# Constant products on TensorE ahead of the first loads, and a reordered first pass, in a four-layer graph network

## The edit

TensorE gets three products of a constant tile (`warm`, filled by VectorE) ahead of its wait for the identity matrix, and one of half the width after the second group of transposes; their results go to a bank that is written anew later. In the first pass the products of a graph's adjacency wait for each group's eviction singly, GpSimd does the first graph's rms ahead of the 24-wide power of the degrees (`scales`), VectorE instead of GpSimd adds the second graph's squares, and two of `project0`'s four parts move ahead of `spread_rms(1)`. Two groups of transposes of pair 1 stand at the head of pass 1, not eight.

```diff
@@ -107,6 +107,7 @@
         unit = sb("unit", [P, 2 * NB])
         spare = sb("spare", [1, 8])
         table = sb("table", [P, 1])
+        warm = sb("warm", [P, NODES])
 
         def const(name, rows=P):
             a, w = cols[name]
@@ -257,6 +258,7 @@
         sp_act = sem("sp_act")
         fus_exp = sem("fus_exp")
 
+        warm_sb = sem("warm_sb")
         ones_sb = sem("ones_sb")
         setup_dve = sem("setup_dve")
         rowsum_sb = sem("rowsum_sb")
@@ -325,7 +327,7 @@
         L0_LOADS = 4
         LOADS = 7 + 3 * NG
         SETUP = 8
-        EARLY = (NB, NB)
+        EARLY = (2, 0)
         block = ctx.enter_context(nc.Block())
 
         def take_wait(n):
@@ -436,6 +438,14 @@
         def _(pe):
             mm = nc.tensor.matmul
             tp = nc.tensor.transpose
+
+            def keep_busy(n, width=NODES):
+
+                for _ in range(n):
+                    mm(bank[7][:, 0:width], warm[:, 0:P], warm[:, 0:width], start=True, stop=True)
+
+            pe.wait_ge(warm_sb, 1)
+            keep_busy(3)
             pe.wait_ge(ident_in, 16)
 
             def body(t, h, q, one, two_):
@@ -481,8 +491,11 @@
 
                 def neighbours0(s, j):
 
+                    if first:
+                        pe.wait_ge(adjT_sb, 4 * s + j + 1)
+                    elif j == 0:
+                        pe.wait_ge(adjT_sb, 4 * a(s))
                     if j == 0:
-                        pe.wait_ge(adjT_sb, 4 * a(s))
                         pe.wait_ge(x_in[q][s], 16 * h + 16)
                         if s == 0 and two_:
                             pe.wait_ge(yT_sb, c(1))
@@ -658,6 +671,8 @@
                 if first:
                     for j in range(NB):
                         transpose_adjacency(0, j)
+                        if j == 1:
+                            keep_busy(1, NODES // 2)
                     for j in range(NB):
                         neighbours0(0, j)
                     self0(0)
@@ -666,6 +681,7 @@
                     for k in range(HB):
                         hidden(0, k)
                     degrees()
+                    pe.wait_ge(adjT_sb, 2 * NB)
                     for j in range(NB):
                         neighbours0(1, j)
                     self0(1)
@@ -758,7 +774,14 @@
                     for s in range(2):
                         last = tp(bank[5][0:GI, s * D:(s + 1) * D], vgT[:, s, :, :].rearrange("p g i -> p (g i)"), ident)
                     last.then_inc(vg_ps, 1)
-                if one:
+                if first:
+                    project0(0, 0)
+                    project0(0, 1)
+                    sum_squares(1)
+                    project0(0, 2)
+                    project0(0, 3)
+                    spread_rms(1)
+                elif one:
                     project0(0, 0)
                     sum_squares(1)
                     project0(0, 1)
@@ -769,7 +792,7 @@
                         last = mm(bank[6][0:GI, s * D:(s + 1) * D], ahatT[r][s][0:GI, :], vg[0:GI, s, :],
                                   start=True, stop=True)
                     last.then_inc(og_ps, 1)
-                if one:
+                if one and not first:
                     spread_rms(1)
                     project0(0, 2)
                     project0(0, 3)
@@ -950,6 +973,7 @@
         def _(dve):
             V = nc.vector
 
+            V.memset(warm[:, :], 0.5).then_inc(warm_sb, 1)
             V.memset(ones[:, :], 1.0).then_inc(ones_sb, 1)
 
             def weights():
@@ -1071,15 +1095,15 @@
 
                 def add_squares(s):
 
-                    if t == 0 and s == 0:
-                        dve.wait_ge(sq_sb, 2)
+                    if t == 0:
+                        dve.wait_ge(sq_sb, 4 * s + 2)
                         V.tensor_tensor(sqT[s][:, 0, :], sqT[s][:, 0, :], sqT[s][:, 1, :], ALU.add).then_inc(sq01_sb, 1)
-                    if s == 0:
+                    if s == 0 or t == 0:
                         dve.wait_ge(sq_sb, 4 * a(s))
                         V.tensor_tensor(sqT[s][:, 2, :], sqT[s][:, 2, :], sqT[s][:, 3, :], ALU.add).then_inc(sq23_sb, 1)
-                        dve.wait_ge(sq23_sb, t + 1)
+                        dve.wait_ge(sq23_sb, t + 2 if t else s + 1)
                     else:
-                        dve.wait_ge(sq23_pool, t + 1)
+                        dve.wait_ge(sq23_pool, t)
                     dve.wait_ge(sq01_sb, a(s))
                     V.tensor_tensor(sqT[s][:, 0, :], sqT[s][:, 0, :], sqT[s][:, 2, :], ALU.add).then_inc(sqsum, 1)
 
@@ -1460,9 +1484,7 @@
                     pool.wait_ge(step, at + 6)
                     G.tensor_tensor(rC[b], vC[b], power, ALU.pow).then_inc(done, 1)
 
-                if t == 0:
-                    scales()
-                elif one:
+                if one and t:
                     add_squares(0)
                 if three and one:
                     last_scale(t - 2, 0)
@@ -1471,13 +1493,15 @@
                 if one:
                     inverse_rms(0)
                     if t == 0:
+                        scales()
                         l0_input(0)
-                    add_squares(1)
+                    else:
+                        add_squares(1)
                 if two_:
 
                     pool.wait_ge(l1_step, 3 * u + 3)
                     l2_scale(1, NB, vB[:, :, 1:NB], rest_step, 6 * u)
-                if one:
+                if one and t:
                     pool.wait_ge(sq_sb, 8 * t + 8)
                     G.tensor_tensor(sqT[1][:, 2, :], sqT[1][:, 2, :], sqT[1][:, 3, :], ALU.add).then_inc(sq23_pool, 1)
                 if two_:
```

## The computation

```python
def layer0(x, adjacency, epsilon, W1, b1, rms_weight, W2, b2):
    agg = epsilon * x + einsum("bnm,bmd->bnd", adjacency, x)
    h = agg @ W1 + b1                                  # 128 -> 512
    h = silu(h * rsqrt(mean(h * h, -1) + 1e-6) * rms_weight)
    return h @ W2 + b2                                 # 512 -> 128
x = layernorm(x + layer0(x, adj, ...))
x = layernorm(x + layer1(x, adj, ...))   # d^-1/2 adj d^-1/2 (x W) + b
x = layernorm(x + layer2(x, adj, ...))   # groups of the first 25 nodes
x = layernorm(x + layer3(x, adj, ...))   # x W_self + (I - A_norm) x W_neigh, softplus
```

## The kernel as it stood

| | before |
|---|---|
| time, median of 3 | 511.04 us (509.35 to 511.33) |
| profiled execution, its own time | 511.09 us |
| its span | 509.3 us |
| TensorE matmul busy | 473.8 us (93%) |
| VectorE busy | 360.7 us (71%) |
| GpSimd busy | 277.5 us (54%) |
| ScalarE busy | 223.8 us (44%) |
| chain that ended last, TensorE's share | 79% |
| mean granted clock | 0.964 |

### One profiled run, no edit

One profiled execution on the slowest core, in us unless ns is written; L12 is line 12 of the kernel. 1 busy time (PEld: TensorE's weight loads), 2 busy tenths in 40 slices (PEclk: granted clock), 3 DMA queues, 4 the chain that ended last, 5 costly groups with the idle time before them and its releaser, 6 DMA issues.

```text
span 509.3 us, 8198 instructions
## 1 busy us (share of the span) xinstructions
PE 473.8 (93%) x2880; PEld 362.8 (71%) x2880; DVE 360.7 (71%) x1196; ACT 223.8 (44%) x421; POOL 277.5 (54%) x394
## 2 busy tenths in 40 slices
PE   5968999999999999999999999999999999998791
PEld 3548557986589657996599766996589766995791
DVE  3455755977697867976688857876689766877566
ACT  3442438325653348424654337524573347523010
POOL 0282435941796447842687437852587527852522
PEclk9997999999999998999999998999999999999677
DMA  8650000600043001600024001500025001000002
GB/s 267 162 188 1 2 1 1 207 1 1 0 142 109 0 2 42 206 2 1 1 92 157 1 0 42 191 17 1 1 49 201 1 1 40 3 1 2 0 22 62
DMA packets 32751, 28.28 MB, mean 56 GB/s; under 512 B 4041, under 2 KB 24774, under 8 KB 32710
## 3 DMA queue, kind: packets, MB, share of 16 engines
q1 hardware_dynamic: 32710, 27.75, 17.2%
HBM read 23.55 MB, written 4.19 MB: 54 GB/s over the span
## 4 chain that ended last, share of the span: by engine, by line
PE 79%; DVE 12%; issue 3%; POOL 2%; ACT 1%; DMA 1%; POOLq 0%; SPq 0%; DVEq 0%; ACTq 0%
PE bank L613 11%; PE bank L489 11%; PE bank L522 11%; PE bank L477 10%; PE bank L556 6%; PE bank L470 6%; PE bank L746 4%; PE bank L506 3%; PE bank L625 3%; PE bank L723 3%; PE bank L533 3%; DVE x L1095 2%; PE bank L589 2%; DVE hT L1090 2%; PE bank L497 1%
## 5 line engine op out<-in xcount | busy, mean ns | idle before, releaser
L556 PE MATMUL bank<-w,hT 128*128 128x128 f32 x512 | 67.5, 282 | 1.9 <-ACT hT L912 1.9
L556 PEld LDWEIGHTS bank<-w,hT 128*128 128x128 f32 x512 | 62.9, 197 | 2.3 <-ACT hT L912 2.3
L522 PE MATMUL bank<-aggT,w 128*128 128x512 f32 x128 | 64.1, 625 | 0.2
L489 PE MATMUL bank<-adjT,xin 128*128 128x512 f32 x128 | 63.4, 615 | 0.8 <-ACT adjT L840 0.8
L912 ACT ACTIVATE hT<-hT,rmsc 128x512 f32<-128x512 f32 x64 | 43.0, 714 | 44.5 <-DVE hT L1090 44.3
L477 PE MATMUL bank<-adjT,x1s 128*128 128x512 f32 (+2 forms) x144 | 60.9, 546 | 1.5 <-DVE x1s L1275 1.5
L613 PE MATMUL bank<-vs,adjT 128*128 128x128 f32 x512 | 61.5, 276 | 0.0
L613 PEld LDWEIGHTS bank<-vs,adjT 128*128 128x128 f32 x512 | 59.5, 193 | 0.0
L840 ACT ACTIVATE adjT<-bank 128x512 f32<-128x512 f32 x64 | 38.0, 596 | 34.4 <-PE bank L470 34.4
L470 PEld LDWEIGHTS bank<-con,adjn_both 128*128 128x128 f32 x256 | 31.9, 146 | 27.4 <-issue 22.9
L1389 POOL TENSOR_TENSOR vE<-mv,ln_eps 128x8 f32<-128x8 f32 (+1 forms) x8 | 3.8, 469 | 83.5 <-DVE mv L1014 83.5
(11 more groups left out here) (143 smaller groups left out, 932.3 us busy)
## 6 DMA issues: line engine op xcount, KB each, us to landing
adjn_both<-adj SPq DMA_DIRECT2D x15, 1024.0 KB, 8.0
xin<-x SPq DMA_DIRECT2D x16, 256.0 KB, 7.5
out<-yout SPq DMA_DIRECT2D x16, 256.0 KB, 2.3
adjn_both<-adj SPq DMA_DIRECT2D x2, 512.0 KB, 4.4
gw<-L_gnn_W SPq DMA_DIRECT2D x1, 640.0 KB
gw<-L_gnn_W SPq DMA_DIRECT2D x5, 128.0 KB
w<-L_gnn_W SPq DMA_DIRECT2D x2, 256.0 KB, 6.4
con<-shape_constants SPq DMA_DIRECT2D x1, 268.5 KB, 7.5
```

The lines of the kernel that those rows point to most:

```text
L489: mm(bank[4 if s == 0 else 0][:, :], xin[q][s][:, j, :], adjT[q][s][:, j, :], start=(j == 0), stop=False)
L522: mm(hidden_bank(s, k)[:, :], w1[:, k * P:(k + 1) * P], aggT[s][:, :], start=True, stop=True).then_inc(hid_ps, 1)
L556: last = mm(b[:, i * P:(i + 1) * P], hT[s][:, k, i * P:(i + 1) * P], w2[:, k, :], start=(k == 0 and i == 0), stop=(k == HB - 1 and i == NB ...
```

## Measured

Run time went down by 1.0%.

| | before | after |
|---|---|---|
| time, median of 4 | 511.06 us (509.35 to 511.33) | 505.44 us (504.54 to 506.22) |
| ratio, 95% interval | | 0.9896 (0.9868 to 0.9925) |
| profiled execution, its own time | 511.09 us | 504.54 us |
| its span | 509.3 us | 502.7 us |
| TensorE matmul busy | 473.8 us | 469.6 us |

A forecast was written before the change was run, and what follows sets the result against it. TensorE's chain of waits was taken to bound the kernel from the second pass on. Front 3.0, middle 4.5 and tail 0.5 less 1.0 for the clock gave 7.0 us saved: 504.0 us, within 500.5 to 508.0.

The forecast's parts named there:

- A microsecond saved in the first pass reaches the end: First pass: TensorE idles there and bounds the kernel from the second pass on, so savings should reach the end.
- The front saves 3.0 us: Start of the first pass: the first aggregate is done at 13.5 us, not 16.4, saving 3.0 us.
- The constant products bring full pace early: TensorE's start: transposes begin 1.1 us late but at full pace; eight products take 3.66 us, not 6.10.
- The middle saves 4.5 us: First pass, rms to first residual: the residual that starts at 46.27 us comes about 4.5 us sooner, beside the front's 3.0.
- The tail saves 0.5 us: Pass boundary: neighbour products start before the second graph's norm is ready and hide most evictions; perhaps 0.5 us.
- The clock costs 1.0 us in the mean: GpSimd's wait at 11.5 us and the sparse stretch around 32 us may each bring the half level back; 1 us or so.
- The named way to the other side: First pass: pace not raised before transposes end, 1.1 us delay stays, half clock voids moved work: 512.5 us; slower: 0.04.

The follow-up runs named there:

- change, projections back: The changed kernel with the four parts of the first graph's second product where they stood before: 506.10 us, ratio 0.9920.
- change again: The changed kernel, nothing altered, run once more for comparison on the same chip as the middle alone: 504.49 us, ratio 0.9901.

## Looking back

### Why the prediction held, and where its sum was off

The main cause of the gain is the new order of the middle of the first pass: rms ahead of the degree power on GpSimd, the second graph's squares on VectorE, and two parts of the second product ahead of the spread of the second rms. "The middle" is this stretch, "the front" the time up to the first graph's aggregate, "the tail" the boundary to the next pass; "half level" is a granted clock of 0.50. With the edits of the middle alone the kernel ran at 0.9898 (0.9864 to 0.9933) of the time before, the whole change on the same chip at 0.9901 (0.9865 to 0.9937), and the constant products alone at 0.9967 (0.9945 to 0.9990). That run of the middle alone had none of the edits of the front and not the shorter head of the next pass, so they aren't needed for the gain. Its size is explained only in part: by the medians the middle alone saved 5.3 us, and its one profile, of its slowest run, shows the first residual 2.73 us sooner and, later, two passes lengthened by the clock where the profile of before has three.

*A microsecond saved in the first pass reaches the end.* Right. The second residual, at the end of the pass, started 6.04 us sooner, a transpose in pass 1 6.24 us sooner, and the span was 6.6 us shorter; the remaining few tenths lie in later passes: of those lengthened by a dip of the granted clock, three in either profile, the last took 58.68 us before and 58.23 us after. This profile was of the fastest of four runs; by the medians the gain was 5.6 us.

*The front saves 3.0 us.* This is the step that was mis-sized: it saved 1.52 us in the profile (the first aggregate's eviction started at 14.94 us, not 16.46 us). The forecast let the products run from 7.9 us and took epsilon's landing at 11.97 us from the profile of before. In the changed kernel's profile x ended the wait at 9.46 us and epsilon landed at about 13.1 us. The constant products aren't to blame for that: with the middle alone, and no constant products, GpSimd's work on epsilon also started as late, at 13.20 us. With epsilon's small load issued ahead of the second graph's 1 MB, the aggregate came at 13.49 us. That is the forecast place only by luck: there epsilon had landed by 9.29 us, and the products, which started at 9.42 us and not at 7.9, set the time. In a second profile of the changed kernel the products ran from 8.35 us, near the forecast, and TensorE then waited 2.08 us for epsilon, so epsilon's landing is what cost the front its missing time. The forecast took it for a fixed number, and over the profiles with this load in its old place GpSimd's work on it started between 11.97 and 13.20 us.

*The constant products bring full pace early.* In all five profiles that have them they did. The table has, in us, the starts and durations of the first records on TensorE, and what ended its last wait before the first products of an adjacency:

| profile | six constant records | first transposes | first eight products | wait before these |
|---|---|---|---|---|
| change | 1.45, 4.44 | 5.73, 8 in 1.04 | 9.46, 3.67 | 1.12 for x |
| change again | 1.45, 4.61 | 5.90, 8 in 1.04 | 8.35, 3.64 | none |
| change, projections back | 1.45, 5.21 | 6.50, 8 in 1.04 | 8.95, 3.60 | none |
| change, epsilon earlier | 1.45, 5.49 | 6.73, 8 in 1.27 | 9.42, 3.60 | none |
| constant products alone | 1.45, 4.32 | 5.61, 8 in 1.04 | 9.06, 3.70 | 0.84 for ScalarE's eviction |
| before | | 5.21, 16 in 3.90 | 9.89, 6.10 | 0.78 for ScalarE's eviction |
| middle alone | | 5.57, 16 in 3.90 | 10.25, 5.88 | 0.78 for ScalarE's eviction |
| change, no constant products | | 5.92, 16 in 3.90 | 9.61, 4.10 | none |

The forecast had the six constant records from about 1.3 to 6.3 us, an estimate of 5.0 us that lies between the measured 4.32 and 5.49. It had the transposes 1.1 us late: they started 0.4 to 1.5 us behind those of the profile of before, and at full pace, eight in 1.04 us, in four profiles; in the fifth the first eight took 1.27 us and the next eight 1.14 us, as long as in the changed kernel. The products took 3.60 to 3.70 us, as forecast, but started at 8.35 to 9.46 us and not at 7.9. That ScalarE's evictions set the order is shown only where TensorE waits for all four of them. The next wait was for epsilon, and in the changed kernel TensorE's product with it started 1.09 us after GpSimd had begun its 2.04 us (14.25 against 13.16 us), about the half that the forecast took.

But full pace had little to win there, since the next wait ended with a DMA, and without the constant products, all else as changed, the kernel took 503.19 us (ratio 0.9876, 0.9833 to 0.9920), no slower. The pace rose by itself 4.4 us after TensorE's first transpose in that run's profile, and 9.3 us after it in the profile of before. The first aggregate came at 14.84 us there, so the front's gain was there without them. That kernel lets the products wait for each eviction singly, and the kernel before waits for all four, which costs TensorE 0.78 us; no run has this edit alone, so how the front's gain parts between the edits stays open. The moment of the rise varies: the same six records of the constant products, started at 1.45 us, took 4.32 us in one profile and 5.49 us in another.

*The middle saves 4.5 us.* Measured in the profile: 6.03 - 1.52 = 4.51 us. That this agrees is in part luck, since the parts that the forecast named (1.6 us for the earlier normalisation, 0.1 to 0.5 for the squares, about 2 for the moved parts of the second product) make only 3.7 to 4.1 us. The first normalisation came 1.67 us sooner than the front explains (33.08 to 29.89 us, less 1.52), as forecast. The squares on VectorE then kept that lead (38.01 to 34.87 us, less 1.52: 1.62 us) and added nothing. This part is steady: from the second aggregate's eviction to the last addition of squares it took 11.3 us in both profiles with the old order of rms and squares, and 9.7 us in all six with the new one.

The rest, 2.9 us, came with the moved parts of the second product and the clock together. The forecast let both moved parts of the second product run inside the wait for the second rms, at the half level. That step failed where the half level came: in two profiles with the new order the sixteen records took 3.76 and 3.44 us, and the second rms was ready 2.1 and 1.8 us before TensorE came to spread it. From the last addition of squares to the first residual it took 8.05 and 7.01 us there, against 7.52 to 8.26 us in the three profiles with the old order, which all had the half level. In the changed kernel the clock stayed at 1.00, the sixteen records took 2.03 us, and this stretch took 5.37 us. So at the half level these profiles show no clear gain from the moved parts, and with the parts put back alone the time was 506.10 us (0.9920, 0.9898 to 0.9943), not clearly more than the whole change. The half level came in all three profiles with the old order of the parts and in two of five with the new one. None shows the old order at the full level; whether the new order is what keeps the clock up, or only makes it likelier, stays open.

*The tail saves 0.5 us.* It saved about 0.2 (6.04 us at the second residual, 6.24 us in pass 1). From the first residual of the first pass to that of the next it took 49.89 to 49.91 us in the three profiles with eight groups of transposes at the head, and 49.68 to 49.72 us with two in four of five; the fifth had a dip of the clock there and took 51.05 us. Fewer transposes at the head let the first graph's products start sooner, and TensorE then stood 1.53 us for the second graph's scaled norm, which the eight transposes had filled before.

*The clock costs 1.0 us in the mean.* In the first profile after it cost nothing (the column reads 1.00 from 30 to 50 us); in a second profile of the same kernel the wait of 2.08 us for epsilon was followed by a granted clock of 0.50 and cost 1.16 us. The stretch behind 30 us had it in two profiles of variants with the new order, at 2.69 us (17.74 against 15.05 us from the second aggregate's eviction to the first residual) and 1.64 us (16.69 against 15.05). A term for it was right to be in the sum. With the front as it was measured, the sum would be 1.5 + 4.5 + 0.2 - 1.0 = 5.2 us, against 5.6 us by the medians.

The named way to the other side, that the constant products don't raise the pace and the moved work saves nothing, didn't happen: the new order saved 1.8 us (19.56 against 17.74) even where the clock was at half in both kernels, 1.6 of it by rms and squares. Its price was also mis-added: with the delay of 1.1 us and nothing saved the time is 511.0 + 1.1 = 512.1 us, not 512.5.

### What to carry to other kernels

Before paying for full pace early, look at what ends the next wait: in this kernel it was a load of 0.5 KB behind 1 MB, and raising the pace ahead of it brought 0.3% by itself and nothing that shows on top of the rest. What paid was order in a stretch where the engine waits anyway. A short operation ahead of a 4 us one on the same engine, with the squares behind it moved to VectorE, gave 1.6 us in all six profiles that have it. Ready matrix work put into the wait for the next scale is less certain: it fits the wait at the full level (2.03 us), and at the half level it took 3.4 us and more, outlasted the wait, and held up the spread behind it. A gain that leaves gaps on TensorE should carry a term for the clock, because the same order of work may or may not bring the half level: in this stretch it came in two of the five profiles with the new order.

### What the runs showed that had not been expected

The first rise of TensorE's pace came at very different ages of the work: 4.4 us after the first transpose in one profile, about 9.3 and 9.1 us after it in two others, with 3.90 us of back-to-back transposes ahead in all three. The two late ones had 0.78 us of waiting between the transposes and the products and the early one had none; three profiles don't tell whether that or chance made the difference. And the granted clock's column reads 1.00 in the first stretches (0 to 15 us of the profile of before) although a 128x512 record went every 0.85 us there and every 0.43 us later; only the spacing of the records shows the half level before the first rise.

The mean granted clock of a run largely goes with its time: of 12 runs of the kernel before on the last chip, eleven had 0.963 or 0.964 and took 508.86 to 511.56 us, and the one that had 0.968 took 505.98 us. The changed kernel's runs there went from 502.55 us at 0.973 to 508.08 us at 0.963. That spread of 5.5 us is as large as the whole gain, and it is why differences of a microsecond or two between these variants stay unsettled.
